# Softmax row sums in attention: a ones column plus a broadcast matmul, or one 128x128 ones block

### Which function is being tuned?

```python
xn = layernorm(x)                                   # (8, 2048, 2048), over the last axis
q, k, v = xn @ wq, xn @ wk, xn @ wv                 # 16 heads of 128, rope on q and k
scores = einsum('bqhd,bkhd->bhqk', q, k) / sqrt(128) + causal
attn = softmax(scores)
out = einsum('bhqk,bkhd->bqhd', attn, v) @ wo
w_t = clip(round(wf / mean(abs(wf))), -1, 1) * mean(abs(wf))
y = x + out + (einsum('bsi,oi->bso', xn, w_t) + bias)
```

### What does the change do?

The column of ones (128x1) becomes a block of ones (128x128), so that the row sums arrive in all 128 partitions of `pF`. Ln and Exp then run on 128 partitions instead of one and write the broadcast reciprocal straight into SBUF, now in two buffers. The broadcast matmul and VectorE's copy of its result are gone, and the next chunk's first row-sum matmul waits for Ln instead of for that copy. The matmul of the quantization's scale, which shares `pF`, gets its waits rewritten to match.

```diff
-                        e.matmul(pF[0:1, col0:CW], onc[:, :], et[slot][:, col0:CW],
+                        e.matmul(pF[:, col0:CW], onm[:, :], et[slot][:, col0:CW],
                                  start=(kt == 0), stop=(kt == nkt - 1))
...
                 @on("scalar")
-                def _(e, pe_pv=pe_pv_done):
+                def _(e, pe_pv=pe_pv_done, pln=prev_lnrb_ac[0]):
                     e.wait_ge(sems["pe"], pe_pv)
-                    e.activation(out=lnr[:, :], in_=pF[0:1, 0:CW], func=AF.Ln).then_inc(sems["ac"], 1)
+                    if pln:
+                        e.wait_ge(sems["ac"], pln)
+                    e.activation(out=lnrb[:, :], in_=pF[:, 0:CW], func=AF.Ln).then_inc(sems["ac"], 1)
                 ac_lnr = bump("ac")
+                rs_gate_ac[0] = ac_lnr
...
-                    e.activation(out=invr[gp][:, :], in_=lnr[:, :], func=AF.Exp,
+                    e.activation(out=invb[gp][:, :], in_=lnrb[:, :], func=AF.Exp,
                                  scale=-1.0).then_inc(sems["ac"], 1)
...
-                    @on("tensor")
-                    def _(e, ac_inv=ac_inv, bc_gate=bc_gate_dv):
-                        e.wait_ge(sems["ac"], ac_inv)
-                        if bc_gate:
-                            e.wait_ge(sems["dv"], bc_gate)
-                        e.matmul(pF[:, 0:CW], onr[:, :], invr[gp][:, :], start=True,
-                                 stop=True).then_inc(sems["pe"], 1)
...
                     @on("vector")
...
-                        e.wait_ge(sems["pe"], pe_bc)
+                        e.wait_ge(sems["ac"], ac_inv)
                         if prev_norm:
                             e.wait_ge(sems["dv"], prev_norm)
-                        e.tensor_copy(invb[:, :], pF[:, 0:CW]).then_inc(sems["dv"], 1)
-                        e.wait_ge(sems["dv"], dv_invb)
...
-                        e.tensor_tensor(out=oTs[hb][:, cs], in0=pv[:, 0:CW], in1=invb[:, :],
+                        e.tensor_tensor(out=oTs[hb][:, cs], in0=pv[:, 0:CW], in1=invb[gp][:, :],
                                         op=ALU.mult).then_inc(sems["dv"], 1)
```

More of the change, by code:

```diff
@@ L54, in build_nc @@
     onr_d = nc.dram_tensor("onr", [1, 128], BF16, kind="ExternalInput").ap()
+    onm_d = nc.dram_tensor("onm", [128, 128], BF16, kind="ExternalInput").ap()
     onrf_d = nc.dram_tensor("onrf", [1, 128], F32, kind="ExternalInput").ap()
@@ L73, in build_nc @@
         onr = sb("onrs", [1, 128], BF16)
+        onm = sb("onms", [128, 128], BF16)
         onrf = sb("onrfs", [1, 128], F32)
@@ L103, in build_nc @@
         et = [sb1(f"et{i}", [128, CW], BF16) for i in range(4)]
-        lnr = sb1("lnr", [1, CW], F32)
-        invr = [sb1(f"invr{i}", [1, CW], BF16) for i in range(2)]
-        invb = sb1("invbb", [128, CW], F32)
+        lnrb = sb1("lnrb", [128, CW], F32)
+        invb = [sb1(f"invbb{i}", [128, CW], F32) for i in range(2)]
         vtrash = sb1("vtrash", [128, NT * 128], BF16) if DBG_V_TRASH else None
@@ L152, in build_nc @@
         for dst, src in [(c2, c2_d), (s2, s2_d), (tri, tri_d), (onc, onc_d),
-                         (oncf, oncf_d), (onr, onr_d), (onrf, onrf_d)]:
+                         (oncf, oncf_d), (onr, onr_d), (onrf, onrf_d), (onm, onm_d)]:
             dma("sync", "c", (lambda dst=dst, src=src: (dst[:, :], src, False)))
@@ L296, in _ @@
             @on("tensor")
-            def _(e, dv_red=dv_red, bcg=max(bc_gate_dv, rs_gate_dv[0]), acg=cnt["ac"]):
+            def _(e, dv_red=dv_red, acg=cnt["ac"]):
                 e.wait_ge(sems["dv"], dv_red)
-                if bcg:
-                    e.wait_ge(sems["dv"], bcg)
                 e.wait_ge(sems["ac"], acg)
@@ L325, in plan_quant_reduce @@
             d0 = bump("dv")
-            nonlocal_holder["bc_gate_dv"] = d0
-            rs_gate_dv[0] = d0
+            nonlocal_holder["rs_pe"] = pe_bc
             @on("vector")
@@ L436, in build_nc @@
         gchunk = [0]
-        rs_gate_dv = [0]
-        prev_bc_pe = [0, 0]
-        bc_gate_dv = 0
+        rs_gate_ac = [0]
+        rs_gate_pe_extra = [0]
+        prev_lnrb_ac = [0]
+        prev_invb_dv = [0, 0]
         et_slot_pe = [0] * 4
@@ L537, in plan_att_chunk @@
             def plan_att_chunk(c, h=h, hb=hb, tvh=tvh, soh=soh):
-                nonlocal bc_gate_dv, prev_norm_dv
+                nonlocal prev_norm_dv
                 gp = gchunk[0] % 2
@@ L598, in _ @@
                           ac_exp=exp_acs[kt], mdv=mask_dvs[kt],
-                          rs_gate=rs_gate_dv[0] if kt == 0 else 0,
+                          rs_gate=rs_gate_ac[0] if kt == 0 else 0,
+                          rs_pe=rs_gate_pe_extra[0] if kt == 0 else 0,
                           pv_gate=pv_gate_dv[gp] if kt == 0 else 0, vr=vr):
@@ L605, in _ @@
                             if rs_gate:
-                                e.wait_ge(sems["dv"], rs_gate)
+                                e.wait_ge(sems["ac"], rs_gate)
+                            if rs_pe:
+                                e.wait_ge(sems["pe"], rs_pe)
                             if pv_gate:
@@ L631, in _ @@
                 @on("scalar")
-                def _(e, ac_lnr=ac_lnr, gp=gp, pbc=prev_bc_pe[gp]):
+                def _(e, ac_lnr=ac_lnr, gp=gp, pnv=prev_invb_dv[gp]):
                     e.wait_ge(sems["ac"], ac_lnr)
-                    if pbc:
-                        e.wait_ge(sems["pe"], pbc)
-                    e.activation(out=invr[gp][:, :], in_=lnr[:, :], func=AF.Exp,
+                    if pnv:
+                        e.wait_ge(sems["dv"], pnv)
+                    e.activation(out=invb[gp][:, :], in_=lnrb[:, :], func=AF.Exp,
@@ L637, in _ @@
                                  scale=-1.0).then_inc(sems["ac"], 1)
                 ac_inv = bump("ac")
+                prev_lnrb_ac[0] = ac_inv
                 def plan_tail(ac_inv=ac_inv, cs=cs, c=c, gp=gp, pv=pv):
-                    nonlocal bc_gate_dv, prev_norm_dv
-                    @on("tensor")
-                    def _(e, ac_inv=ac_inv, bc_gate=bc_gate_dv):
-                        e.wait_ge(sems["ac"], ac_inv)
-                        if bc_gate:
-                            e.wait_ge(sems["dv"], bc_gate)
-                        e.matmul(pF[:, 0:CW], onr[:, :], invr[gp][:, :], start=True,
-                                 stop=True).then_inc(sems["pe"], 1)
@@ L650, in plan_tail, with _ @@
-                    pe_bc = bump("pe")
-                    prev_bc_pe[gp] = pe_bc
-                    dv_invb = bump("dv")
+                    nonlocal prev_norm_dv
                     dv_norm = bump("dv")
                     @on("vector")
-                    def _(e, pe_bc=pe_bc, cs=cs, pv=pv, dv_invb=dv_invb,
+                    def _(e, ac_inv=ac_inv, cs=cs, pv=pv, gp=gp,
                           spl_gate=oTs_spl[hb] if (h >= 2 and c == 0) else 0,
                           prev_norm=prev_norm_dv):
-                        e.wait_ge(sems["pe"], pe_bc)
+                        e.wait_ge(sems["ac"], ac_inv)
@@ L668, in _ @@
                                         op=ALU.mult).then_inc(sems["dv"], 1)
-                    bc_gate_dv = dv_invb
-                    rs_gate_dv[0] = dv_invb
+                    prev_invb_dv[gp] = dv_norm
                     pv_gate_dv[gp] = dv_norm
@@ L675, in plan_background @@
             def plan_background(c, h=h):
-                nonlocal bc_gate_dv
                 if h == 0 and c < CH - 1:
@@ L684, in plan_background @@
                         quant_thr_dv[0] = plan_quant_reduce()
-                        bc_gate_dv = max(bc_gate_dv, nonlocal_holder.get("bc_gate_dv", 0))
+                        rs_gate_pe_extra[0] = nonlocal_holder.get("rs_pe", 0)
                         plan_quantB_tile(0, quant_thr_dv[0])
@@ L1026, in _consts @@
     onrf = np.ones((1, 128), np.float32)
-    return c2, s2, tri, onc, oncf, onr, onrf
+    onm = np.ones((128, 128), BF)
+    return c2, s2, tri, onc, oncf, onr, onrf, onm
 def kernel(L0_attn_x, L0_attn_wq, L0_attn_wk, L0_attn_wv, L0_attn_wo,
@@ L1038 @@
     fb = np.ascontiguousarray(np.asarray(L0_ffn_bias, dtype=np.float32)).reshape(1, E)
-    c2, s2, tri, onc, oncf, onr, onrf = _consts()
+    c2, s2, tri, onc, oncf, onr, onrf, onm = _consts()
     nc = build_nc()
@@ L1045 @@
             "fbias": fb, "c2t": c2, "s2t": s2, "tri": tri, "onc": onc,
-            "oncf": oncf, "onr": onr, "onrf": onrf,
+            "oncf": oncf, "onr": onr, "onrf": onrf, "onm": onm,
         })
```

### What does the profiler show before the change?

How to read it: one execution, slowest core, us unless ns; L and a number is a source line. 1 busy time by engine, 2 the same in 40 slices (tenths; PEclk the granted TensorE clock), 3 DMA queues, 4 the chain that set the end, 5 groups by cost and what they waited for, 6 DMA issues and landing times. The chain is left out here.

```text
span 2140.1 us, 29782 instructions; the slowest of 8 cores (2068.8 to 2140.1 us)
## 1 busy us (share of the span) xinstructions
PE 1734.6 (81%) x9284; PEld 854.9 (40%) x9284; DVE 715.7 (33%) x1463; ACT 555.9 (26%) x897; POOL 100.5 (5%) x117
## 2 busy tenths in 40 slices
PE   0044368899999999899998999999927999999999
PEld 0011122233333333233243333333316777777777
DVE  0132242335444364474474464544400100111111
ACT  0322145353453422423414413423310000000000
POOL 1000001001000000000000000000000000000000
PEclk9977688999999999999999999999968999999999
DMA  9965828025426433524624624500074465564662
GB/s 177 112 101 47 104 45 143 24 66 109 82 67 106 84 64 77 107 58 83 114 56 88 114 48 55 77 18 6 8 186 123 103 141 124 124 144 116 132 140 73
DMA packets 350246, 194.92 MB, mean 91 GB/s; under 512 B 240019, under 2 KB 338324, under 8 KB 343700
## 3 DMA queue, kind: packets, MB, share of 16 engines
q0 software_dynamic: 139040, 92.29, 26.0%
q1 hardware_dynamic: 190612, 80.28, 18.6%
q10 hardware_dynamic: 20448, 20.46, 2.9%
HBM read 177.25 MB, written 32.51 MB: 98 GB/s over the span
## 5 line engine op out<-in xcount | busy, mean ns | idle before, releaser
L576 ACT ACTIVATE et<-pC,bias 128x512 bf16<-128x512 f32 (+3 forms) x240 | 150.1, 625 | 705.2 <-PE pC L563 701.8
L473 PE MATMUL pA<-xnT,wslk 128*128 128x512 bf16 x480 | 121.2, 410 | 148.9 <-DMA xnT<-xnn 148.9
L610 PE MATMUL pF<-et,oncs 128*1 128x512 bf16 (+3 forms) x640 | 229.5, 359 | 11.1 <-DVE et L587 6.1
L473 PE MATMUL pB<-xnT,wslv 128*128 128x512 bf16 x480 | 115.4, 396 | 73.3 <-DVE prawk L488 73.3
L587 DVE TENSOR_TENSOR et<-et,trim 128x128 bf16<-128x128 bf16 x256 | 57.4, 225 | 338.5 <-ACT et L576 335.5
L612 PE MATMUL pG<-et,vh 128*128 128x512 bf16 (+3 forms) x384 | 146.5, 382 | 0.0
L961 DVE TENSOR_TENSOR osl<-pA,xsl 128x256 f32<-128x256 f32 x64 | 27.2, 425 | 356.3 <-PE pA L945 181.0
L610 PEld LDWEIGHTS pF<-et,oncs 128*1 128x1 bf16 x640 | 50.6, 79 | 222.8 <-issue 215.2
L576 ACT ACTIVATE et<-pD,bias 128x512 bf16<-128x512 f32 (+3 forms) x208 | 130.5, 627 | 24.7 <-PE pD L563 22.9
L473 PEld LDWEIGHTS pA<-xnT,wslk 128*128 128x128 bf16 x480 | 48.0, 104 | 211.6 <-issue 169.2
L576 ACT ACTIVATE et<-pH,bias 128x512 bf16<-128x512 f32 (+1 forms) x192 | 118.3, 616 | 30.2 <-PE pH L563 28.4
(11 more groups left out here) (100 smaller groups left out, 2043.6 us busy)
## 6 DMA issues: line engine op xcount, KB each, us to landing
xst<-wf POOLq DMA_DIRECT2D x32, 1024.0 KB, 12.5
xst<-x POOLq DMA_DIRECT2D x16, 1024.0 KB, 13.8
woc<-wo POOLq DMA_DIRECT2D x16, 1024.0 KB, 12.5
wtc<-wtT_scr SPq DMA_DIRECT2D x16, 1024.0 KB, 6.8
xsl<-x SPq DMA_DIRECT2D x128, 128.0 KB, 3.8
y<-osl ACTq DMA_DIRECT2D x128, 128.0 KB, 3.6
wslq<-wq POOLq DMA_DIRECT2D x16, 512.0 KB, 7.9
wslk<-wk POOLq DMA_DIRECT2D x16, 512.0 KB, 9.6
```

What stands on the lines that cost most here:

```text
L473: e.matmul(pp[:, 0:CW], wsl[:, it * 128:(it + 1) * 128], bass.AP(xnT, it * S + c * CW, [[NT * S, 128], [1, CW]]), start=(it == 0), stop=False)
L576: e.activation(out=et[slot][:, col0:CW], in_=pc_[:, col0:CW], func=AF.Exp, scale=INV_SQRT_D, bias=bias3[:, :]).then_inc(sems["ac"], 1)
L610: e.matmul(pF[0:1, col0:CW], onc[:, :], et[slot][:, col0:CW], start=(kt == 0), stop=(kt == nkt - 1))
```

### How long did it take before?

| what | value |
|---|---|
| time, median of 2 runs | 2141.49 us (2132.49 to 2150.5) |
| the profiled execution's own time | 2141.61 us |
| its span on the slowest core (core 3) | 2140.1 us |
| spans of the 8 cores | 2068.8 to 2140.1 us |
| granted TensorE clock, core 3 | 0.939 |
| busy: TensorE, weight loads, VectorE, ScalarE | 1734.6, 854.9, 715.7, 555.9 us |
| TensorE busy from 1080 to 1560 us | 443.14 of 480 us |

### What did the forecast say?

The prediction took TensorE to bound the kernel where the change acts, with much time between matmuls. From 2141 us it subtracted 110 for key tiles and 51 for tails: 1980 us, between 1945 and 2035.

### What happened to the run time?

Faster: a run takes 8.9% less time than it did.

| | before | after |
|---|---|---|
| median | 2131.81 us (10 runs) | 1944.12 us (11 runs) |
| ratio, 95% interval | | 0.911 (0.9068 to 0.9152) |
| the profiled execution's own time | 2141.61 us | 1939.54 us |
| span, core 3 (the slowest in both) | 2140.1 us | 1938.0 us |
| granted TensorE clock, core 3 | 0.939 | 0.949 |

The kernel is 8.9% faster, 187.7 us by the medians. In a few runs, here and in the experiments, the cores of one die ran slower (up to 2391 us before, 2162 us after); the ratios leave these runs out and the medians keep them, which matters only in the last experiment (1930.1 us with its slow run, 1924.6 us without).

What follows compares the result with a forecast made beforehand.

Steps and rivals of the forecast that it cites:

- the key tiles: Attention's score, row-sum and value matmuls: with one weight shape, a tile falls from 0.84 to 0.65 us; 110 us saved.
- the tails: Ends of chunks, where TensorE waits for the reciprocal and runs the broadcast: 3.2 us a head saved, 51 us in 16.
- the cut from 122 to 110: Key tiles: 640 x 0.19 = 122 us, taken as 110 since the first chunks wait for exp and masks.
- The 0.19 of the steady stretch: Steady attention: saving in us per key tile, from 0.84 to 3 x 0.216 = 0.65 us.
- The rival: Row-sum matmuls: the ones block's loads are not overlapped either; with the clock loss, about 2197 us; slower had chance 0.02.
- a danger: TensorE's clock: denser full-width matmuls get less clock and become 8% slower, 107 us lost; slower had chance 0.02.
- 1340 us of TensorE work: TensorE work before 1560 us, which the slower case took to be slowed by 8%, a loss of 107 us.
- the base: The time of the kernel before, from which the forecast subtracted its savings: 2141 us in its sum.
- VectorE's 64 copies: VectorE's copy of the broadcast result, 64 of them: claimed to be off the path, no saving counted.

Runs made afterwards that it cites:

- the last experiment: The changed kernel with the third chunk's Ln moved behind the fourth chunk's first exp and its reciprocal behind the third exp, heads 2 to 15: 1930.05 us, ratio 0.9034.

### Why was the prediction right in its causes and short by the clock?

Measured: 2131.8 to 1944.1 us, 187.7 us less, ratio 0.911. Forecast: 1980 us, between 1945 and 2035; the measured time lies 0.9 us below that range. The sum was 110 us for the key tiles (the score, row-sum and value matmuls of 128 keys each) plus 51 us for the tails (reciprocal, broadcast and scaling at the end of each chunk of queries). Both terms held. The step that failed is that the sum had no term for TensorE's clock, which the change raised, worth some 31 us.

**The main cause is the shape of the row-sum weights.** As long as the ones were a 128x1 column between matmuls with 128x128 weights, neither the column nor the weights behind it were loaded ahead; each began with its own matmul, 0.30 to 0.31 us after the matmul before instead of 0.216. A key tile took 0.84 us; with the 128x128 block it takes 0.65. With the block alone, and the old tail kept, the kernel took 2032.1 us (ratio 0.954); with the new tail and the column put back it took 2058.0. Added up over the trace, and with what the clock cost taken out (see below), this part is worth 93.0 us in heads 2 to 15 and 12.7 in heads 0 and 1: 105.7 us, against 110 forecast. **This step was right**, in mechanism and size. Only the cut from 122 to 110 was right for the wrong reason: it was made because the first chunks of a head wait for exps and masks, but they gained 0.17 us a tile as the others did (0.16 to 0.17). The 0.19 of the steady stretch is the average of no chunk. The rival, that the block's loads would not overlap either, fell: they start 0.22 us early.

What makes the difference is not that the weights are a single column. With 96 columns of ones the key tile stays at its short time (1934.1 us, one run), with 64 it goes back to the long one (2056.2 us, one run). These two kernels, and the one with the column put back, leave part of the output unnormalized, which doesn't change what TensorE has to do elsewhere. The Trainium skill, TensorEngine Tiling (Array Packing), section Tiling Modes, gives the column shapes as 128, 64 and 32 and says that "Changing tiling mode (not just tile) drains the TensorE"; the runs agree, if 96 columns take the 128 shape. The Trainium skill, TensorE: Matmul & The Clock Gate, section Architectural detail: the array is 16× 32×32, not 1× 128×128, says that the engine's queue can pull weight loads ahead of matmuls in flight; the early loads at equal shape show this, and the late ones show that it stops at a change of shape.

**The tails were right too, a little low.** The forecast took 2.0 us at the end of a head, 1.1 behind the third chunk and 0.3 for each of the other two, 3.7 a head, and cut that to 3.2. In heads 2 to 15 of core 3, the clock taken out, it measured 28.8 / 14 = 2.06 us at the end of a head, 13.7 / 14 = 0.98 behind the third chunk and 7.7 / 14 = 0.55 for the rest: 50.2 us, 3.6 a head; with 4.7 in heads 0 and 1 it is 54.9, against 51.

**What the sum lacked is TensorE's clock.** Before, the granted clock fell to its lower level (1.2 of 2.4 GHz) behind the third chunk of each of heads 2 to 15 on core 3, after TensorE had waited about 1.7 us for the reciprocal: with three more falls elsewhere 61.4 us at half clock in these heads, and the forecast's own trace had 0.6 us matmuls there. After the change it is 17.1 us. Half of the difference, 22.2 us, is time won. Three kernels with the block show that half is the right price: the fourth chunks of heads 2 to 15, from the first row-sum to the last value matmul, take 121.1 us in the changed kernel, 121.3 with the old tail and 121.1 with the wait put back, each less half of its 13.7, 35.1 and 12.2 us at half clock. Heads 0 and 1 add 8.5 by the same count (88.7 to 71.7 us), 30.7 in all; no run isolates why the clock fell less there. The forecast named the clock only as a danger, by denser matmuls, and density did not lower it. It also priced that danger with 1340 us of TensorE work, which is the length of the stretch from 220 to 1560 us; the busy time before 1560 us was 1232 us.

The three parts sum to 105.7 + 54.9 + 30.7 = 191.3 us on core 3, as much as heads 0 to 15 became shorter there (1157.5 to 992.1 and 209.7 to 183.8). That is 30 us more than the 161 forecast: the missing clock term is 31, and the misses of the other two (4 too much, 4 too little) nearly cancel. By the medians the saving is 187.7, or 27 more than forecast. The rest of the 36 us by which the forecast was high is the base: it started from 2141.5, a median of two runs, and ten runs give 2131.8. Either of the two, put right, would have moved the range down far enough to hold the measured time.

**What the falls come from was tested.** With TensorE's wait for the reciprocal put back into the changed kernel, and nothing else, the time at half clock rose from 17.1 to 75.1 us and the kernel took 2010.6 us. With Ln and the reciprocal of the third chunk moved behind the next chunk's first exps, the wait there fell from 1.58 to 0.55 us, half clock to 3.4 us, and the kernel took 1930.1. So most falls follow TensorE's waits for ScalarE, of 1.6 to 2.2 us. Not every such wait makes one: the changed kernel still has 14 waits of about 1.6 us behind third chunks and falls behind only four of them, and the kernel before waited 1.71 us at the end of each head too, with a fall behind only one of these 14. With short tails but the column put back, 44.4 us at half clock remained, and half of those falls lay at the first chunk of a head, where the changed kernel waits nearly as long and fell once. So thin attention, with the column's slower pace, has a share that waits of that size do not explain. How the two act together was not settled.

ScalarE did not become the bound: its exp, 0.625 us on average, fits into 0.65. VectorE's 64 copies (43.9 us) are gone; the forecast took them to be off the path, and no run took them out alone.

### What carries over to other kernels?

When matmuls of full width alternate with a narrow one, compare the starts, not the recorded lengths. Here the sign was a load that begins with its own matmul instead of 0.22 us before it, in the middle of a steady stream; padding the narrow weights to full width cost nothing in TensorE time and took out some 0.09 us on either side. If the padding also does work that another instruction did (here the broadcast over partitions), a wait goes with it. And where TensorE waits on another engine, as for 1.6 to 2.2 us here, look at the granted clock behind the wait: what it loses there is to be priced as well, not only the wait.

### What did the runs show of the hardware that was not expected?

- 96 columns run as 128 do (0.508 us per key tile in third chunks in both), 64 columns slightly worse than one column (0.704 against 0.679).
- Two changes that each gave 82.5 and 60.9 us in heads 2 to 15 gave 165.4 together. The ones block with the old tail had more time at half clock (85.3 us) than the kernel before (61.4), though it waits no longer (1.71 us): its falls came behind the third and the fourth chunk of a head, those of before nearly all behind the third.
- Ln on 128 partitions takes ScalarE 0.60 us, on one partition 0.59: spreading the row sums over all partitions ahead of Ln was free there.
